# Backward counts as bytes in reading order, widened by ScalarE, and one PSUM bank per direction

### What does this kernel compute?

```python
# second block (two-way): augmented edges
src = concat([src0, dst0, loop]); dst = concat([dst0, src0, loop])
deg = segment_sum(ones, dst); dis = where(deg > 0, rsqrt(maximum(deg, 1.0)), 0.0)
agg = segment_sum(x[src] * (dis[src] * dis[dst])[:, None], dst)
out = relu(agg @ W.T + bias)
# third block (one-way)
deg = segment_sum(ones, col); dinv = where(deg > 0, rsqrt(deg), 0.0)
out = segment_sum((seq @ W)[row] * (dinv[row] * dinv[col])[:, None], col) + b
# fourth block, three times (one-way, edge weights w)
norm = dinv[src] * w * dinv[dst]
out = segment_sum((x @ W)[src] * norm[:, None], dst) + b
# each block: x = layernorm(x + block(x))
```

### What was edited?

`counts_rev` becomes a byte tensor laid out by group of four source blocks, so that l1's load of one backward chunk is a run of 3,584 bytes a partition where it was seven rows of 1,024. ScalarE widens each chunk in l1 from bytes to bf16 (`widen`, two buffers), and VectorE and TensorE wait for that instead of for the DMA. While the counts are built, a strip of a wide block fills one bank with forward counts, one with backward counts and one with weights; before, each of its two pairs had a bank with both directions, and the third bank held the weights. ScalarE's part in the loop over remaining edges, and its first load of `left`, come behind the first chunks' widening in l1 and l2.

```diff
@@ -60,6 +60,7 @@
 F32 = mybir.dt.float32
 BF16 = mybir.dt.bfloat16
 I32 = mybir.dt.int32
+U8 = mybir.dt.uint8
 U32 = mybir.dt.uint32
 ALU = mybir.AluOpType
 ACT = mybir.ActivationFunctionType
@@ -151,7 +152,7 @@
 
 
         counts_fwd = nc.dram_tensor("counts_fwd", [NB, P, NP], BF16).ap()
-        counts_rev = nc.dram_tensor("counts_rev", [NB, P, NP], BF16).ap()
+        counts_rev = nc.dram_tensor("counts_rev", [GROUPS, P, NB, GB * P], U8).ap()
         weights_fwd = nc.dram_tensor("weights_fwd", [NB, P, NP], F32).ap()
 
 
@@ -414,7 +415,8 @@
             msg = x_room[:, RING * TH * FD:(RING + 4) * TH * FD].rearrange("p (q e) -> p q e", q=4)
             edge = rows_a[0:ED + 1, 8 * P * HALF:8 * P * HALF + 4 * TH * P].rearrange("p (h e) -> p h e", h=2)
             hot = sb("hot", [P, 4, TH, W], F32, c)
-            st_cnt = sb("st_cnt", [P, STAGES, 2, 4 * P], BF16, c)
+            st_fwd = sb("st_fwd", [P, STAGES, 4 * P], BF16, c)
+            st_rev = sb("st_rev", [P, STAGES, 4 * P], U8, c)
             st_wt = sb("st_wt", [P, STAGES, 4 * P], F32, c)
             deg_in = sb("deg_in", [P, NB, 4], F32, c)
             deg_out = sb("deg_out", [P, NB], F32, c)
@@ -446,11 +448,11 @@
 
             def fills_before(u):
 
-                return min(u, NARROW) * SUBS + max(u - NARROW, 0) * (NK + SUBS)
+                return min(u, NARROW) * SUBS + max(u - NARROW, 0) * 3 * SUBS
 
             def fill_of(u, s, part):
 
-                return fills_before(u) + (s if u < NARROW else 3 * s + min(part, len(sub_pairs(s))))
+                return fills_before(u) + (s if u < NARROW else 3 * s + part)
 
             def fills_of_batch(u, h):
 
@@ -751,40 +753,49 @@
                         pe.wait_ge(hot_d_ready, m + 1)
                         if s == 0:
                             pe.wait_ge(slots_ready, 2 * u + 2)
-                        for j, k in enumerate(sub_pairs(s)):
-                            f = fill_of(u, s, j)
+                        pairs = [(j, k, [q for q in range(2) if 2 * k + q < NB]) for j, k in enumerate(sub_pairs(s))]
+
+                        def bank(part):
+
+                            f = fill_of(u, s, part)
                             if f >= 3:
                                 pe.wait_ge(evicted, f - 2)
-                            b = f % 3
-
-                            rev_at = 2 * P * j if u < NARROW else 2 * P
+                            return ps_mat[:, f % 3, :]
+
+                        def outward(j, k, q):
+
+                            return nc.tensor.matmul(ps_deg[:, 2 * k + q:2 * k + q + 1], hot_s[:, h, j0 + j, q * P:(q + 1) * P],
+                                                    slots[:, u % 2, NV, k:k + 1], start=False, stop=False)
+
+                        if u >= NARROW:
+                            to = bank(0)
+                            for j, k, halves in pairs:
+                                for q in halves:
+                                    nc.tensor.matmul(to[:, (2 * j + q) * P:(2 * j + q + 1) * P],
+                                                     hot_s[:, h, j0 + j, q * P:(q + 1) * P], hot_d[:, h, j0 + j, :],
+                                                     start=True, stop=True)
+                                    mm = outward(j, k, q)
+                            mm.then_inc(filled, 1)
+                        to = bank(1)
+                        for j, k, halves in pairs:
+                            if u < NARROW:
+                                for q in halves:
+                                    outward(j, k, q)
                             rows = hot_d[:, h, j0 + j, :]
-                            halves = [q for q in range(2) if 2 * k + q < NB]
-                            for q in halves:
-                                half = hot_s[:, h, j0 + j, q * P:(q + 1) * P]
-                                if u >= NARROW:
-                                    nc.tensor.matmul(ps_mat[:, b, q * P:(q + 1) * P], half, rows, start=True, stop=True)
-                                nc.tensor.matmul(ps_deg[:, 2 * k + q:2 * k + q + 1], half, slots[:, u % 2, NV, k:k + 1],
-                                                 start=False, stop=False)
-                            nc.tensor.matmul(ps_mat[:, b, rev_at:rev_at + len(halves) * P], rows,
+                            nc.tensor.matmul(to[:, 2 * P * j:(2 * j + len(halves)) * P], rows,
                                              hot_s[:, h, j0 + j, 0:len(halves) * P], start=True, stop=True)
                             mm = nc.tensor.matmul(ps_deg[:, 64 + 4 * u:68 + 4 * u], rows, slots[:, u % 2, 2:NV + 1, k],
                                                   start=False, stop=False)
-                            if u >= NARROW:
-                                mm.then_inc(filled, 1)
+                        mm.then_inc(filled, 1)
                         if u < NARROW:
-                            mm.then_inc(filled, 1)
                             return
-                        f = fill_of(u, s, 2)
-                        if f >= 3:
-                            pe.wait_ge(evicted, f - 2)
-                        for j, k in enumerate(sub_pairs(s)):
-                            for q in range(2):
-                                if 2 * k + q < NB:
-                                    half = hot_s[:, h, j0 + j, q * P:(q + 1) * P]
-                                    for v in range(3):
-                                        mm = nc.tensor.matmul(ps_mat[:, f % 3, (2 * j + q) * P:(2 * j + q + 1) * P], half,
-                                                              hot_w[:, h, v, j0 + j, :], start=(v == 0), stop=(v == 2))
+                        to = bank(2)
+                        for j, k, halves in pairs:
+                            for q in halves:
+                                for v in range(3):
+                                    mm = nc.tensor.matmul(to[:, (2 * j + q) * P:(2 * j + q + 1) * P],
+                                                          hot_s[:, h, j0 + j, q * P:(q + 1) * P],
+                                                          hot_w[:, h, v, j0 + j, :], start=(v == 0), stop=(v == 2))
                         mm.then_inc(filled, 1)
 
                     def edge_part(j):
@@ -847,18 +858,12 @@
                         w = sub_cols(s)
                         if n >= STAGES:
                             act.wait_ge(staged_out[q], 16 * sum(stores(i) for i in range(q, n, STAGES)))
-                        for j, k in enumerate(sub_pairs(s)):
-                            f = fill_of(u, s, j)
-                            if u < NARROW:
-                                break
+                        for part, stage in enumerate((st_fwd, st_rev, st_wt)):
+                            if u < NARROW and part != 1:
+                                continue
+                            f = fill_of(u, s, part)
                             act.wait_ge(filled, f + 1)
-                            n_col = min(2 * P, NP - k * 2 * P)
-                            nc.scalar.copy(st_cnt[:, q, :, j * 2 * P:j * 2 * P + n_col], ps_mat[:, f % 3, :].rearrange(
-                                "p (d c) -> p d c", d=2)[:, :, 0:n_col]).then_inc(evicted, 1)
-                        f = fill_of(u, s, 2)
-                        act.wait_ge(filled, f + 1)
-                        to = st_cnt[:, q, 1, 0:w] if u < NARROW else st_wt[:, q, 0:w]
-                        nc.scalar.copy(to, ps_mat[:, f % 3, 0:w]).then_inc(evicted, 1)
+                            nc.scalar.copy(stage[:, q, 0:w], ps_mat[:, f % 3, 0:w]).then_inc(evicted, 1)
                         if place(u, s) is not None:
                             e = behind(place(u, s), 4, 6)
                             if e is not None and e < HS:
@@ -890,9 +895,9 @@
                         (u, s), q = divmod(n, SUBS), n % STAGES
                         cols = slice(s * 4 * P, s * 4 * P + sub_cols(s))
                         sp.wait_ge(evicted, fill_of(u, s, 2) + 1)
-                        sp.dma_start(counts_rev[u, :, cols], st_cnt[:, q, 1, 0:sub_cols(s)]).then_inc(staged_out[q], 16)
+                        sp.dma_start(counts_rev[s, :, u, 0:sub_cols(s)], st_rev[:, q, 0:sub_cols(s)]).then_inc(staged_out[q], 16)
                         if u >= NARROW:
-                            sp.dma_start(counts_fwd[u, :, cols], st_cnt[:, q, 0, 0:sub_cols(s)]).then_inc(staged_out[q], 16)
+                            sp.dma_start(counts_fwd[u, :, cols], st_fwd[:, q, 0:sub_cols(s)]).then_inc(staged_out[q], 16)
                             sp.dma_start(weights_fwd[u, :, cols], st_wt[:, q, 0:sub_cols(s)]).then_inc(staged_out[q], 16)
                         e = at_place.get(place(u, s))
                         if e is not None and e >= 2 and e % 2 == 0 and e // 2 + 1 < HS // 2:
@@ -1250,7 +1255,8 @@
             with ExitStack() as c:
                 mat = sb(f"mat_{name}", [P, slots, GB, CHK, P], MDT, c)
                 REVS = 3
```

(70 more changed lines are left out.)

### What did one profiled run look like?

How to read it: one execution, slowest core, us unless ns; L and a number is a source line. 1 busy time by engine, 2 the same in 40 slices (tenths; PEclk the granted TensorE clock), 3 DMA queues, 4 the chain that set the end, 5 groups by cost and what they waited for, 6 DMA issues and landing times. The chain is left out here.

```text
span 5124.1 us, 82768 instructions
## 1 busy us (share of the span) xinstructions
PE 4014.4 (78%) x30767; PEld 2672.8 (52%) x30767; DVE 3067.1 (60%) x6135; ACT 1489.9 (29%) x3024; POOL 2748.4 (54%) x2361
## 2 busy tenths in 40 slices
PE   2888888888888753258887888688978889887888
PEld 2666777777777643234443444344444555544444
DVE  5899777877777785835553233345435555622554
ACT  0334455555545441200000000123214433412332
POOL 3677666676667600046662666366426656615663
PEclk6777788888888886679998988799989999998999
DMA  4444566666666542079995666578745545536776
GB/s 150 118 127 145 178 197 196 209 194 199 195 198 201 189 152 85 29 246 323 323 319 173 205 206 193 190 276 282 280 149 177 181 170 190 185 113 234 282 256 243
DMA packets 611991, 1019.31 MB, mean 199 GB/s; under 512 B 90372, under 2 KB 417056, under 8 KB 611208
## 3 DMA queue, kind: packets, MB, share of 16 engines
q1 hardware_dynamic: 475788, 773.72, 44.3%
q0 software_dynamic: 90848, 199.74, 13.5%
q10 hardware_dynamic: 44956, 40.55, 2.5%
HBM read 736.98 MB, written 276.75 MB: 198 GB/s over the span
## 5 line engine op out<-in xcount | busy, mean ns | idle before, releaser
L874 POOL DMA_INDIRECT x<-p_table,src_i x832 | 1159.7, 1394 | 639.7 <-DVE x L613 345.4
L1393 POOL DMA_INDIRECT rows_b<-x_table,low_src x552 | 578.2, 1047 | 654.5 <-POOLq L141 312.3
L1472 PE MATMUL po_l3b<-mat_l3b,rows_b 128*128 128x512 f32 (+1 forms) x1372 | 583.0, 573 | 28.7 <-DMA mat_l3b<-weights_fwd 22.4
L1393 POOL DMA_INDIRECT rows_a<-h_table,low_src x412 | 443.0, 1075 | 300.3 <-DVE split_l3b L1684 176.0
L856 ACT CAST st_cnt<-ps_mat 128x512 bf16<-128x512 f32 (+1 forms) x825 | 445.4, 585 | 483.0 <-PE ps_deg L771 277.0
L786 PE MATMUL ps_mat<-rows_a,hot_s 128*128 128x128 bf16 x4851 | 400.5, 240 | 120.8 <-issue 77.1
L1472 PE MATMUL po_l3a<-mat_l3a,rows_a 128*128 128x512 f32 (+1 forms) x882 | 391.6, 589 | 47.2 <-DMA mat_l3a<-weights_fwd 34.7
L1472 PE MATMUL po_l3c<-mat_l3c,rows_a 128*128 128x512 f32 (+1 forms) x882 | 391.2, 591 | 28.5 <-DMA mat_l3c<-weights_fwd 22.8
L786 PEld LDWEIGHTS ps_mat<-rows_a,hot_s 128*128 128x128 bf16 x4851 | 324.4, 108 | 164.3 <-issue 98.0
L1472 PEld LDWEIGHTS po_l3b<-mat_l3b,rows_b 128*128 128x128 f32 x1372 | 248.6, 201 | 255.3 <-issue 231.0
L1393 POOL DMA_INDIRECT rows_a<-x_table,low_src x276 | 284.0, 1029 | 164.0 <-issue 84.0
(11 more groups left out here) (407 smaller groups left out, 7402.4 us busy)
## 6 DMA issues: line engine op xcount, KB each, us to landing
weights_fwd<-st_wt SPq DMA_DIRECT2D x396, 256.0 KB
mat_l<-counts_fwd SPq DMA_DIRECT2D x112, 896.0 KB
mat_l3a<-weights_fwd SPq DMA_DIRECT2D x56, 1792.0 KB
mat_l3c<-weights_fwd SPq DMA_DIRECT2D x56, 1792.0 KB
counts_rev<-st_cnt SPq DMA_DIRECT2D x588, 128.0 KB
rev_l<-counts_rev SPq DMA_DIRECT2D x84, 896.0 KB
mat_l3b<-weights_fwd SPq DMA_DIRECT2D x42, 1792.0 KB
counts_fwd<-st_cnt SPq DMA_DIRECT2D x396, 128.0 KB
```

The costliest lines, as they stand in the source:

```text
L874: pool.indirect_dma_start(ring[:, j % RING, t * FD:(t + 1) * FD], None, p_table, bass.IndirectOffsetOnAxis(src_i[:, j * TH + t:j * TH + t ...
L1393: pool.indirect_dma_start(ring[:, j % RL, t, :], None, table, bass.IndirectOffsetOnAxis(low_src[:, j * TH + t:j * TH + t + 1].bitcast(U32), 0)
L1472: mm = nc.tensor.matmul(po[:, p % 2, k, 0:nb * P].rearrange("p (d c) -> p d c", c=P), rows[:, s, k * P:(k + 1) * P], cols, start=(s == 0 a ...
```

### What were the times without the change?

| | before |
|---|---|
| median of 3 runs | 5137.84 us (5122.08 to 5139.11) |
| profiled execution, its own time | 5125.85 us |
| span in the profile | 5124.1 us |
| PE / DVE / ACT / POOL busy | 78% / 60% / 29% / 54% |
| DMA moved | 1019.31 MB, mean 199 GB/s |

### What was expected?

The prediction took transfers to bound l1 before the change and TensorE after it. About 48 us gained less 8 us for widening, with 0 for the count stage, made 40 us off: 5098 us, range 5060 to 5140.

### Did it help?

The edit cost 0.83% of the run time.

The changed kernel is slower: a median of 5177.08 us over ten runs (5162.37 to 5191.65) against 5136.87 us over ten runs of the kernel before (5121.73 to 5151.73), a ratio of 1.0083 with a 95% interval of 1.0061 to 1.0104. By the ratio that is about 42 us; the two medians lie 40 us apart. The profiled execution took 5144.15 us with a span of 5142.4 us. It is quicker than every timed run of the changed kernel, so the two profiles show only 18 us of the 42.

What follows compares the result with a forecast made beforehand.

Steps and rivals of the forecast that it cites:

- step 4: Count building: same TensorE matmuls and ScalarE full evictions, one more small eviction per wide block off the path; counted 0.
- Step 1: In l1: transfers set the pace; halving backward bytes hands it to TensorE and removes about 48 us of its waits.
- Step 2: In l1: ScalarE widens a chunk of 3,584 elements in about 3.2 us, 84 of them in 267 us.
- Step 3: In l1: widening two chunks ahead mostly hides; 8 us charged for l1's start and ScalarE's waits for VectorE's norms.
- The rival named in the prediction: In l1: ScalarE behind norm steps widens late, 6 us at each of 13 groups, about 5170 us; slower given 0.08.
- the smaller stores: Count building: may save part of the 29.4 us for which evictions waited for stores; counted 0.

### Why was the prediction wrong?

The forecast was 40 us faster (5098 us), and the kernel became 42 us slower.

**The main cause.** The widening of each backward chunk by ScalarE was put between its landing and VectorE's adding, and TensorE waits for the adding. That made the two-way layer l1 25.8 us longer in the profile (602.2 us from its first matmul to the next layer's, 576.4 before), and 23.5 to 27.4 us longer in three more profiles with the same code there. With the backward counts left in bf16 in the new order, and no widening, l1 took 563.1 us. So the widening, bytes included, cost 39 us in l1 against the same layout without it. That is the larger part of the loss; the rest, 17 us here, lies outside l1 and its cause is open (step 4).

**How it costs, in two parts.** Both were lifted one at a time, and each alone was enough. First, ScalarE works in order and stood behind VectorE's norm step before it widened the next chunk; TensorE idled 5.55 us at four such places, 3.7 and 3.2 us at two more. With that one widening ahead of the wait l1 took 572.8 us, 29.4 less. Second, the backward load was issued behind the wait for a free forward buffer, so load, widening (3.18 us a chunk), adding (2.02 us) and multiplying formed a loop through three buffers, 11.6 us from free to ready, where TensorE has two chunks of about 5 us to work on. With the backward load issued ahead of that wait l1 took 552.9 us, 49.3 less than changed and 23.5 less than before, while the gaps at the norm steps stayed. A kernel with both edits was not run.

**Step 1, transfers bound l1 before: right as a rate, wrong in what follows.** The prediction said that half the backward bytes would end the transfers' hold and that TensorE would then set the pace, with 48 us to gain: most of the 39.8 us that TensorE waited for VectorE's adding and half of the 20.1 us for the sums behind it. The second came about, 20.1 became 12.9 us. The first went the other way, to 57.1 us. The DMA share did fall, from 0.91 to 0.66, near the 0.7 forecast. But the pace went to the chain of land, widen and add. A share of 0.66 over a stretch says nothing of how long one chunk takes from a free buffer to a finished sum. The Trainium skill, "Perfetto Trace Analysis", section "Optimization Strategy", says that one gap repeating for a stretch on the engine that should be saturated can mean too few buffers. The trace agrees in part: nineteen gaps of 1 to 3 us recur in l1 with three forward buffers, and five were left when the load and the widening no longer held those buffers; no run here has more buffers, and the gaps of 5.55 us came from ScalarE's order. The longer runs in DRAM had no price in the prediction; with the bytes of before they gave 13.3 us (563.1 against 576.4). And the term was too large: the best of the kernels run here, with the bytes and the loop lifted, gained 23.5 us in l1, about half of 48.

**Step 2, the widening's duration: right.** 3.2 us were forecast for a chunk and 84 of them 267 us; the trace has a mean of 3174 ns and 266.4 us. The Trainium skill, "ScalarE: Activation LUTs", section "What ACT_TABLE_LOAD costs", gives 186 ns and 0.833 ns an element for an ACTIVATE with immediate scale and bias, on fp32 and bf16 alike. Applied to this cast from bytes that is an estimate of 3.17 us for 3,584 elements; the trace agrees with its 3174 ns.

**Step 3, the widening hides two chunks ahead, for 8 us in all: wrong, and this failed most.** Two chunks ahead is ScalarE's place in its program, not a lead in time. The trace has it start when the load lands, 6.2 us after the buffer was free (109.4 us of idle time ended by that transfer), or when VectorE's norm is done. It was ahead only in groups that have no forward chunks, waiting 33.3 us for TensorE to free a widened buffer. Where 8 us were charged, the widening with its bytes cost 39 us against the same layout in bf16, and l1 lost 25.8 us net of all that the change gave.

The rival named in the prediction, ScalarE held behind the norm steps, was the right mechanism for one of the two parts. It put 6 us at each of 13 groups; the gaps came at six of them, where forward chunks were still to be added, four of 5.5 us and two of 3.7 and 3.2 us, and the part was worth 29 us. The loop through the forward buffers was not thought of. That this rival's 5170 us lies near the measured 5177.08 is partly luck: 17 us of the loss came from outside l1, where the rival had nothing.

**The slower clock after a gap was left out.** Three windows of the changed kernel: a gap at 2322.6 to 2328.1 us, the 4.9 us right behind it, and the 10 us after those:

```profile
2322.60:2328.10 5.50, 0.00 (x0) 0.00 (x0) 2.05 (x2) 3.35 (x2) 4.59 (x4) 0.89 0.96 332
2328.10:2333.00 4.90, 4.86 (x12) 1.80 (x13) 4.39 (x11) 3.27 (x2) 0.80 (x1) 0.50 0.28 97
2333.00:2343.00 10.00, 10.00 (x71) 5.51 (x69) 6.03 (x8) 3.73 (x2) 7.02 (x5) 0.96 0.68 214
```

TensorE did nothing for 5.50 us and then had a granted clock of 0.50, the lower level of 1.2 GHz, for the next 4.90 us: 12 matmuls took 5.30 us where the 12 behind the gap of 1.86 us at 2317.53, at a granted clock of 1.00, took 2.76. So a gap of 5.55 us cost 8.1. Behind a gap of 1.62 us with the widening moved ahead the 12 took 2.76 us. Not every shorter gap was free of it: behind one of 2.43 us in the changed kernel 12 matmuls took 4.45 us.

Over all of l1 the slower matmuls weigh more than the idle time. The windows are, in this order, l1 of the kernel before, of the changed kernel, with one widening ahead of the norm step, and with the backward load first:

```profile
2195.00:2771.00 576.00, 466.02 (x2945) 238.04 (x2942) 292.42 (x468) 10.54 (x26) 308.35 (x277) 0.92 0.89 290
2196.00:2798.00 602.00, 482.66 (x2946) 241.97 (x2944) 292.32 (x469) 280.06 (x116) 328.96 (x277) 0.90 0.65 212
2205.00:2777.00 572.00, 467.28 (x2944) 236.96 (x2941) 291.29 (x466) 280.70 (x116) 314.11 (x277) 0.93 0.68 223
2236.00:2789.00 553.00, 466.08 (x2948) 238.96 (x2949) 292.66 (x468) 279.27 (x116) 330.30 (x278) 0.91 0.70 232
```

With the same matmuls TensorE was busy 466.02 us before and 482.66 us in the changed kernel. So 16.6 us of l1's loss are slower matmuls and 9.4 us idle time. With either edit the busy time came back, to 467.28 and 466.08 us. The granted clock of the four windows, 0.92, 0.90, 0.93 and 0.91, doesn't follow the busy time closely, so that the lower clock is all of the 16.6 us isn't shown.

**Step 4, the count stage costs nothing: wrong by about 20 us as far as the runs tell, its cause open.** The prediction said that TensorE gets the same matmuls and ScalarE the same evictions, so that a bank for each direction is free. With the new banks, and of the rest of the change only ScalarE's later start on the remaining edges, the kernel took 1.0062 of before (1.0023 to 1.0101) in five runs. In its profile neither l1 (577.0 us, 576.4 before) nor l2, the layer behind it (459.7 us, 463.5 before), was longer, so the later start, which acts there, isn't what cost. In five kernels with the new banks filled as in the change, one of them run twice, what l1 doesn't explain was 0.18 to 0.61%, 0.40% on the mean, 20 us; from l2's first matmul to the end of the span their profiles took 2344.6 to 2361.0 us, 2353.0 before, so most of it lies ahead of l1. All this speaks for the banks, but it doesn't show them as the cause. With all the change but the banks, and with other bytes of the same number in place of the byte counts, the kernel took 1.0048, which is l1's loss and no more. Yet that was in the one series in which the kernel before took 5199.12 us, where it took 5119.63 to 5136.87 us in the others, and in that series a kernel with new banks lost nothing either (0.9994). So a difference between the series explains these two kernels as well as the banks do.

How a bank for each direction could cost time isn't known. Uneven filling (eight matmuls in one bank, four in the other, where it was six and six) was tried by evening it out: alone it gave the 0.9994, in the changed kernel 1.0101 in another series, so it isn't shown either. TensorE's waits for evictions don't decide: 93.1 us in the one profile before, 87.4 to 125.3 in those with new banks, 116.5 in one with the old. That the smaller stores saved anything isn't shown; no run tests them alone.

The sum of what was found: about 26 us in l1 and about 17 us outside it, for 42 measured; when the changed kernel was run again, 23.5 and about 22 us.

### What carries over to other kernels?

Fewer bytes help a stage only if what replaces them isn't longer on the way from a free buffer to finished operands: add up free, issue, land, convert, combine for one chunk, and compare it with what the consumer has in the other buffers, whatever the DMA share says. An engine that is idle 98% of a stage (here 10.54 us busy in 525) is still a poor place for a conversion if its program holds it behind another engine's slow step; look where in its order the new work stands, and put the conversion ahead of such waits. And issue a load ahead of every wait that it doesn't need: here that change of order alone was worth 49 us in the stage. A wait that repeats can cost more than its own length: here 16.6 of the stage's 26 us were slower matmuls, not idle time. And a profile of each kernel can't price a few tenths of a per cent: here the part ahead of l1 differed by 41 us between two profiles of one kernel.

### What did the runs show of the hardware?

ScalarE's eviction of 128x512 from PSUM costs the same to bytes as to bf16 or f32:

```profile
L866 ACT CAST st_rev<-ps_mat 128x512 uint8<-128x512 f32 x588 | 345.6, 595 | 300.7 <-PE ps_deg L787 212.3 <-remote 31.1 <-DMA counts_rev<-st_rev 22.3
...
L866 ACT COPY st_wt<-ps_mat 128x512 f32<-128x512 f32 x396 | 236.0, 596 | 179.2 <-remote 86.1 <-PE ps_deg L787 47.8 <-PE ps_mat L796 32.8
L866 ACT CAST st_fwd<-ps_mat 128x512 bf16<-128x512 f32 x396 | 233.6, 590 | 444.0 <-PE ps_deg L767 196.8 <-PE ps_mat L796 81.4 <-remote 53.9
```

The means are 595, 596 and 590 ns. Not expected either was how long the count stage varies between executions of one program: l1 began at 2195.6 us in one profile of the changed kernel and at 2237.0 in another, while l1 itself repeated within 3 us and all behind it within 2 us. That is the whole difference between the two spans, 5142.4 and 5183.4 us. And a longer run in DRAM gave time with no byte saved: with the same bf16 counts, 7,168 bytes a partition in one run in place of seven of 1,024, l1 took 563.1 us against 576.4. The one other thing of the change in l1 of that kernel, ScalarE's later start on the remaining edges, left l1 at 577.0 us without the longer runs.
